# Rounding between two steps of the inverses, the state's decay on ScalarE, outputs' state part over two chunks

### What is the reference?

```python
def step(S, inp):                       # one token; S is 64x64 per head, 16 heads
    k_t, q_t, v_t, beta_t, a_t = inp
    S = S * a_t[..., None, None]
    kv_mem = jnp.einsum('bhd,bhde->bhe', k_t, S)
    delta = (v_t - kv_mem) * beta_t
    S = S + k_t[..., :, None] * delta[..., None, :]
    y_t = jnp.einsum('bhd,bhde->bhe', q_t, S)
    return (S, y_t)
...
ctx = _rmsnorm(ys, norm_w) * jax.nn.silu(gate)
attn = ctx @ Wo.T + bo
...
x = x + _layernorm(attn(_layernorm(x)))
x = x + _layernorm(ffn(_layernorm(x)))  # ffn: xd @ wd.T + bias, xd and wd rounded
```

### What was edited?

`inverses` can take a block whose rounding (`round_r`) it runs after its first seven operations (L636 to L646) and before the eighth (L648). The decay of the state, one VectorE instruction per window, becomes eight ScalarE instructions per window, four before and four after ScalarE's copy of the transposed half. The state's part of the even window's outputs moves in part from slot 3 to slot 4.

```diff
@@ -604,7 +604,8 @@
             steps[0] += 1
             return sem["pl"], steps[0]
 
-        def inverses(w):
+        def inverses(w, between=None):
+
 
             b = w % 2
             a3 = s_are[:, b * 4096:(b + 1) * 4096].rearrange("p (n s t) -> p n s t", s=8, t=8)
@@ -644,6 +645,8 @@
             d5 = own(e.tensor_tensor(zt, ab(1, 2, 2), two(tb(4, 1)), ALU.mult))
             e.wait_ge(*d5)
             d6 = own(e.tensor_tensor(z[:, :, :, 0:2], z[:, :, :, 0:2], zt, ALU.add))
+            if between is not None:
+                round_r(between)
             e.wait_ge(*d6)
             d7 = own(e.tensor_tensor(tb(8, 2), z[:, :, :, 0:4:2], two(bb(2, 1)), ALU.mult))
             own(e.tensor_tensor(zt, z[:, :, :, 0:4:2], two(tb(14, 1)), ALU.mult))
@@ -705,10 +708,11 @@
                 round_v(q - 2)
             if q >= 3:
                 residual2(q - 3)
-            if 2 <= q <= NPAIR + 1:
-                round_r(q - 2)
+            rounded = q - 2 if 2 <= q <= NPAIR + 1 else None
             if 2 * q + 2 < NW:
-                inverses(2 * q + 2)
+                inverses(2 * q + 2, rounded)
+            elif rounded is not None:
+                round_r(rounded)
 
 
     def tensor(e):
@@ -1012,7 +1016,9 @@
 
             if q < NPAIR:
                 if slot == 3:
-                    queried(2 * q, *((0, 2), (2, 4), (4, 8))[part])
+                    queried(2 * q, *((0, 1), (1, 3), (3, 5))[part])
+                if slot == 4 and part == 2:
+                    queried(2 * q, 5, 8)
                 if slot == 8 and part == 2:
                     queried(2 * q + 1, 0, 2)
                 if slot == 9 and part == 2:
@@ -1238,6 +1244,14 @@
             if hp0 < hp1 == NP:
                 block.then_inc(*tick("xb%d" % half, w))
 
+        def fade(w, rnd):
+
+            for hp in range(rnd * 4, rnd * 4 + 4):
+                o = w % 2 * 512 + hp * DH
+                last = e.activation(out=s_sgm[:, hp * DH:(hp + 1) * DH], in_=s_s[:, o:o + DH], func=AF.Copy,
+                                    scale=s_gend[:, w * 8 + hp:w * 8 + hp + 1])
+            last.then_inc(*tick("sg", (w, rnd)))
+
 
 
         BLOCKS = (((0, 2), (2, 2), (2, 3), (3, 8), (0, 1), (1, 3), (3, 3), (3, 8)),
@@ -1330,8 +1344,13 @@
                     evict_u(w, c)
                 else:
                     r0 = (w % 2) * 64
+                    if w + 1 < NW:
+                        e.wait_ge(*(at("snew", (w, 1)) if w else at("zero", "all")))
+                        fade(w, 0)
                     e.wait_ge(*at("ut0", w))
                     e.copy(s_utk[r0:r0 + 64, 0:512], P_UT[0:64, :]).then_inc(*tick("utk0", w))
+                    if w + 1 < NW:
+                        fade(w, 1)
                 half = 1 if c < 4 else 0
                 if half or w + 1 < NW:
                     expand(w if half else w + 1, half, *BLOCKS[w % 2][c])
@@ -1662,21 +1681,14 @@
             q, b = w // 2, w % 2
             for c in range(NC):
                 solve(w, c)
-                if c == 7 and w + 1 < NW:
-                    gs = s_gend[:, w * 8:(w + 1) * 8].unsqueeze(2).broadcast_to((128, NP, DH))
-                    s3 = s_s[:, b * 512:(b + 1) * 512].rearrange("p (h e) -> p h e", h=NP)
-                    if w == 0:
-                        e.wait_ge(*at("zero", "all"))
-                    e.tensor_tensor(s_sgm[:].rearrange("p (h e) -> p h e", h=NP), s3, gs, ALU.mult
-                                    ).then_inc(*tick("sg", w))
                 if c == 7:
                     r0 = b * 64
                     e.wait_ge(*at("ut1", w))
                     e.tensor_copy(s_utk[r0:r0 + 64, 512:1024], P_SU[0:64, :]).then_inc(*tick("utk1", w))
                     if w + 1 < NW:
-                        e.wait_ge(*at("sg", w))
                         for rnd, bank in ((0, P_UT), (1, P_SU)):
                             o = (1 - b) * 512 + rnd * 256
+                            e.wait_ge(*at("sg", (w, rnd)))
                             e.wait_ge(*at("su", (w, rnd)))
                             e.tensor_tensor(s_s[:, o:o + 256], s_sgm[:, rnd * 256:(rnd + 1) * 256],
                                             bank[:, 0:256], ALU.add).then_inc(*tick("snew", (w + 1, rnd)))
```

### What did one profiled run look like?

One profiled execution on the slowest core, in us unless ns is written; L12 is line 12 of the kernel. 1 busy time (PEld: TensorE's weight loads), 2 busy tenths in 40 slices (PEclk: granted clock), 3 DMA queues, 4 the chain that ended last, 5 costly groups with the idle time before them and its releaser, 6 DMA issues.

```text
span 1621.3 us, 32688 instructions; the slowest of 8 cores (1607.0 to 1621.3 us)
## 1 busy us (share of the span) xinstructions
PE 1168.9 (72%) x9982; PEld 621.5 (38%) x10096; DVE 975.1 (60%) x2435; ACT 777.6 (48%) x2059; POOL 996.5 (61%) x882
## 2 busy tenths in 40 slices
PE   0568888888989327778777877877777877877852
PEld 0234444444444214334334434434434434434420
DVE  1335767766545024566766766776766766766752
ACT  0146566566565223344554554554554455554432
POOL 6113365464322476656787788787788788787622
PEclk9789999999999755668769778678778779778676
DMA  9936445444352788844765765765866656654000
GB/s 152 175 80 198 133 154 165 137 170 133 120 179 101 178 201 167 176 107 96 172 148 129 161 145 128 160 142 124 172 137 146 146 138 150 149 132 103 27 26 26
DMA packets 184690, 222.32 MB, mean 137 GB/s; under 512 B 86819, under 2 KB 107587, under 8 KB 184522
## 3 DMA queue, kind: packets, MB, share of 16 engines
q1 hardware_dynamic: 176570, 207.61, 51.4%
q0 software_dynamic: 7952, 12.62, 5.1%
HBM read 168.49 MB, written 63.96 MB: 143 GB/s over the span
## 4 chain that ended last, share of the span: by engine, by line
PE 37%; POOL 23%; DVE 14%; issue 13%; ACT 4%; DMA 4%; SPq 2%; another core or an unknown queue 1%; POOLq 0%; DVEq 0%; ACTq 0%
PE bank L739 11%; PE bank L921 6%; POOL pd L665 4%; PE bank L1002 4%; DMA w_v<-Wv 3%; PE bank L911 2%; PE bank L944 2%; POOL ya L687 2%; POOL tx_ L668 2%; POOL tx_ L671 2%; PE bank L900 2%; DVE cx L1649 2%; DVE p_ L1549 2%; PE bank L765 2%; DVE p_ L1559 1%
## 5 line engine op out<-in xcount | busy, mean ns | idle before, releaser
L1549 DVE TENSOR_TENSOR p_<-tx_,bank 128x128 f32<-128x128 f32 x256 | 72.8, 284 | 285.9 <-PE bank L921 189.7
L921 PE MATMUL bank<-bd,utc 64*64 64x64 f32 (+3 forms) x1280 | 164.0, 340 | 78.8 <-ACT utc L1213 58.0
L1237 ACT ACTIVATE bd<-ad,hm 128x96 f32<-128x96 f32 (+1 forms) x512 | 183.7, 419 | 39.9 <-DMA sqk<-qm_ 39.5
L569 POOL TENSOR_TENSOR kd_<-kh_,gneg_ 128x1024 f32<-128x1024 bf16 x16 | 30.4, 1902 | 251.1 <-PE bank L765 194.4
L911 PE MATMUL bank<-idf,u_ 128*64 128x128 f32 x224 | 78.6, 351 | 146.0 <-DVE u_ L1562 95.6
L1213 ACT COPY utc<-bank 64x128 f32<-64x128 f32 x224 | 57.9, 258 | 230.1 <-PE bank L911 230.1
L665 POOL TENSOR_TENSOR pd<-are,tx_ 128x512 f32<-128x512 f32 (+2 forms) x96 | 164.8, 1717 | 0.0
L921 PEld LDWEIGHTS bank<-bd,utc 128*64 128x64 f32 (+1 forms) x1280 | 87.7, 172 | 173.8 <-issue 171.2
L944 PE MATMUL bank<-wo_,idb 128*128 128x512 bf16 x297 | 129.4, 500 | 2.0 <-issue 2.0
L1223 ACT COPY u_<-bank 128x32 f32<-128x32 f32 x224 | 41.8, 187 | 176.2 <-DVE p_ L1559 169.8
L911 PEld LDWEIGHTS bank<-idf,u_ 128*64 128x64 f32 x224 | 27.9, 125 | 216.9 <-issue 214.8
(11 more groups left out here) (196 smaller groups left out, 3090.9 us busy)
## 6 DMA issues: line engine op xcount, KB each, us to landing
are<-sdc SPq DMA_DIRECT2D x64, 1024.0 KB, 13.4
x_<-x SPq DMA_DIRECT2D x16, 512.0 KB, 6.6
sk<-k_ SPq DMA_DIRECT2D x16, 512.0 KB, 6.3
skt<-kt_ SPq DMA_DIRECT2D x16, 512.0 KB, 2.9
sqt<-qt_ SPq DMA_DIRECT2D x16, 512.0 KB, 3.6
sa<-am_ SPq DMA_DIRECT2D x16, 512.0 KB, 3.9
sqk<-qm_ SPq DMA_DIRECT2D x16, 512.0 KB, 5.3
lkt<-skt SPq DMA_DIRECT2D x32, 256.0 KB, 14.8
```

The lines of the kernel that those rows point to most:

```text
L921: mm = e.matmul(r[h2 * 64:(h2 + 1) * 64, :, lo * 8:hi * 8], s_utc[0:k1, u0 + h2 * 64:u0 + (h2 + 1) * 64], bd[:, h2, :, (lo - 1) * 8:(hi - ...
L1237: block = e.activation(out=bd[:, :, hp], in_=ad, func=AF.Copy, scale=s_hm[:, hp:hp + 1])
L1549: first = e.tensor_tensor(p1, sq4(t3, 0), row4(r3[:, :, 0:4]), ALU.mult)
```

### How long did it take before?

| | |
|---|---|
| median of 3 runs | 1626.08 us |
| profiled execution, its own time | 1622.86 us |
| span of its slowest core (all cores) | 1621.3 us (1607.0 to 1621.3) |
| busy: TensorE / VectorE / ScalarE / GpSimd | 1168.9 / 975.1 / 777.6 / 996.5 us |
| chain that ended last: TensorE, GpSimd, VectorE | 37%, 23%, 14% |
| state decay on VectorE (L1670), 31 times | 0.679 / 0.991 / 2.460 us (min, median, max) |
| state's part of the outputs (L900), share of the chain | 2% |
| mean granted clock of TensorE on that core | 0.817 |

### What was predicted before the run?

It took the recurrent stage's serial chain, two windows per round of about 60.6 us, as the bound; gains of 31 - 11 + 4 + 6 = 30 us gave 1596 us, 8 times in 10 between 1578 and 1616.

### Faster or slower?

Faster: a run takes 3.6% less time than it did.

The change takes 1628.32 us (median, with the later runs of the kernel before) to 1565.78 us: ratio 0.9636, 95% interval 0.9589 to 0.9684, which is 59 us (52 to 67). The medians are of all runs; the ratios, and the gains in us worked out from them, leave out the runs that fell in a slower state of the chip, so they differ from the medians by a few us. The profiled execution's spans go from 1607.0 to 1621.3 us down to 1547.4 to 1562.9 us.

A forecast was written before the change was run, and what follows sets the result against it.

The forecast's parts named there:

- The mechanism of the move: GpSimd before the even window: the inverses' first seven operations, 6.76 us, fill its idle 5.93 us; VectorE's wait on them goes.
- The worth of that wait: Even window start on VectorE: 46.3 us in 13 rounds, less about 1.2 us per start left with TensorE, gains 31 us.
- The charge for the later rounding: VectorE's product after the rounding: rounding ends about 0.8 us later, charged in 14 rounds, a loss of 11 us.
- The decay: Moved to ScalarE's waits for the transposes; on VectorE it ended perhaps 0.5 us after them in even windows; gain 4 us.
- the outputs: State's part of the outputs: half a us per round moved into a TensorE wait, a gain of 6 us.
- The slower case: Window boundary: early GpSimd operations slow VectorE, rounding holds each round 2 us more than the wait removed; about 1645 us, chance 0.07.

### Why was the prediction right in direction and half the size?

The kernel went from 1628.32 to 1565.78 us, ratio 0.9636 (0.9589 to 0.9684); the prediction was 1596 us, between 1578 and 1616, from 1626 us: a gain of 30 us where 59 came. The main cause is GpSimd's rounding, put between two steps of the inverses. It took away a wait of VectorE on the inverses at the start of the even window in 13 rounds, and with it an idle stretch of TensorE that had cost TensorE half its clock in the first slots behind it (a round is two windows of eight chunks, the even one in slots 0 to 7, the odd one in slots 8 to 15). With that move alone the kernel took 1586.88 us, ratio 0.9746 (0.9691 to 0.9802), 41 us.

- **The mechanism of the move, right.** The prediction said that the inverses' first seven operations fit into GpSimd's idle 5.93 us and that the wait on them goes. It did: 46.3 us in 13 rounds of VectorE's waits before, none after.
- **The worth of that wait, the step that failed.** The prediction put it at its own length less 1.2 us per window start, 31 us. The last slot of a round lost 2.73 us, a little more than the 2.4 us that this makes in each of 13 rounds. But the wait was priced as time alone. While VectorE waited, TensorE idled 3.97 us; its granted clock then stood at 0.50 (1.2 GHz) in slots 1 and 2, where it is 1.00 and 0.89 after the change, and the three dense matmuls behind the wait took 1.49 us against 0.81 us after the change. Slots 1 and 2, which the change does not touch, lost 1.29 us per round. To show it, the kernel before was run with its wait left as it was and 14 unused matmuls put into it: the wait stayed at 46.3 us, the clock of slots 0 to 2 rose to 1.00, 1.00 and 0.86, and the kernel became 18 us faster (ratio 0.9887, 0.9842 to 0.9933). For the move the prediction had 31 less 11, 20 us; with these 18 it is 38, and 41 were measured, which agrees within the intervals.
- The Trainium skill, "TensorE: Matmul & The Clock Gate", section "HAM oscillation — how this bites in real kernels", describes a loop whose every round begins at the lower clock because a wait in it, there for a DMA, lets TensorE go idle. The traces agree: the mean clock of slot 1 is 0.50 with the wait and 1.00 without it. The prediction does not speak of the clock; of it only the core's mean, 0.817, stands ahead of the prediction, and no row at the boundary.
- **The charge for the later rounding, too low by some 5 us.** The prediction charged 0.8 us in 14 rounds, 11 us, for the product that waits for the rounding. That wait rose by 15.9 us, from 12.6 to 28.5 us, and slot 10, in which it stands, grew by 1.05 us per round (the product itself, beside GpSimd, also went from a median of 1.23 to 1.60 us on the 8 cores).
- **The decay, mis-sized; the outputs, nearly right.** The prediction gave them 4 and 6 us. Alone the decay brought 24 us (ratio 0.9852, 0.9797 to 0.9907) and the outputs 11 us (0.9934, 0.9908 to 0.9960), with 0.49 us per round in slots 3 and 4 where half a us was forecast. The prediction let the decay end 0.5 us after TensorE's transposes in even windows; in the trace it took 2.43 us beside GpSimd's residual sum, ended 1.0 us after them, and TensorE stood 0.70 us for it. Slot 3, which the prediction did not connect with the decay, lost 0.44 us with it alone, at an unchanged clock of 0.50: there VectorE's product of the gate took over 2.2 us beside GpSimd in 17 of 96 rounds instead of 69. Slot 7 lost 0.87 us with the decay alone, and in slots 8 and 9 behind it the mean clock rose from 0.78 and 0.80 to 1.00 and 0.97. That the clock of these two slots came from that shorter stand is not shown: with the 14 unused matmuls it rose nearly as far (0.94 and 0.93), with the decay still on VectorE.
- **The parts do not add.** Alone they bring 41, 24 and 11 us, together 59. By the two ratios (0.9746 and 0.9636) the decay and the outputs add some 18 us to the move, a rough figure, as each ratio is known to about 8 us. The move alone had already raised the clock of slots 8 and 9 to 0.92 and 0.89 and shortened slot 3 by 0.55 us, which can be won only once; that this is the whole overlap is not shown.
- **Given back.** In slots 12 and 13 the clock fell from 0.94 and 0.90 to 0.57 and 0.59, and they grew by 0.33 and 0.40 us per round. The prediction put nothing for this. With the move alone it is there already (0.65 and 0.71). The traces show one thing that goes with it: in slot 10, where VectorE's product waits for the later rounding, TensorE's longest idle stretch was 1.12 us after the change and 1.21 us with the move alone (mean of the 8 cores), and 0.13 us in the kernel before, with the decay alone and with the unused matmuls. That this is the cause was not tested.
- **The slower case** of the prediction (GpSimd's early operations slow VectorE at the boundary) was seen in the rounding constants and not in the state update: on the mean of the 8 cores the first step of the constants took 1.18 us instead of 0.93 and the second 0.88 instead of 0.68, while each half of the update took 0.42 us before and after. (Its time of 1645 us does not come out of its terms: 2 us in each of 14 rounds on top of 1626 us is 1654.) It cost less than the round gained.

### What carries over to other kernels?

A wait of one engine can be worth more than its length if TensorE goes idle behind it: read the granted clock of the stretches that follow, not the mean of the core, and price matmuls there by rows at the other level. Whether a long slot is long for the clock can be asked cheaply by filling the gap with matmuls that nobody reads and leaving the wait in place. Before a slot's gain is put down to the clock, compare rounds of one trace at the same clock: here slot 3 was long for another reason. When an engine sits idle ahead of a queue of work that could already start, put the late item between two early ones, and count what then waits for the late item.

### What did the runs show of the hardware?

Extra matmuls made the kernel faster: 14 in each odd window, together about 3.2 us of TensorE's time, and 18 us less in all, with the mean clock of the cores up from between 0.809 and 0.825 to between 0.848 and 0.870. What the clock is worth differs from slot to slot: slot 1 lost 0.87 us when its clock went from 0.50 to 1.00, while slots 12 and 13 grew by only 0.33 and 0.40 us when theirs fell from 0.94 and 0.90 to 0.57 and 0.59. Slots 4 to 6 stayed between 0.50 and 0.65 in every run, so no run shows what they would gain.

VectorE slowed beside some of GpSimd's instructions and not beside others. The decay took 2.28 to 2.50 us in all the 104 windows of the 8 cores in which GpSimd's residual sum ran beside it; beside only one of the sums of the inverses (62 windows), or with GpSimd idle (11), it took 0.68 us. The product of the gate (128x1024, 16 times) had a median of 2.55 us before and 1.28 us after on the slowest core; with GpSimd idle it took 1.23 us in both kernels, and after the change other GpSimd instructions ran beside it. Before, in two rounds:

```profile
900.74 1.22 DVE L1649 TENSOR_TENSOR cx<-yb,lg 128x1024 bf16<-128x1024 f32 x1
...
960.92 2.62 DVE L1649 TENSOR_TENSOR cx<-yb,lg 128x1024 bf16<-128x1024 f32 x1
```

It stands in slot 3. Before the change that slot took 3.09 us on average in the 22 rounds of the 8 cores in which the product took under 1.5 us, and 3.92 us in the 69 in which it took over 2.2 us, both at a mean clock of 0.50. Slot 3's gain of 0.68 us is for the most part this, and not TensorE's clock. The rounding constants after, with the inverses now beside them:

```profile
907.86 0.74 DVE L1420 TENSOR_SCALAR mg_<-ya 128x1024 int32<-128x1024 int32 x1
...
910.26 1.27 DVE L1426 TENSOR_SCALAR mg_<-mg_ 128x1024 f32<-128x1024 f32 x1
```

and before, with GpSimd idle:

```profile
982.35 0.68 DVE L1407 TENSOR_SCALAR mg_<-mg_ 128x1024 f32<-128x1024 f32 x1
```

The Trainium skill, "GPSIMD Engine Reference", section "Specifications", names VectorE instructions with two SBUF inputs, or in a mode that uses both ports, as those that contend. The decay and the product of the gate have two SBUF inputs, and the rows of them that slowed agree; the rounding constants have one, and no run shows in which mode they ran. VectorE's copy out of PSUM (64x512, L1675) took 0.68 us before and after, with and without GpSimd beside it.
